# A language-model tower on eight Trainium2 cores: the last output of the token attention inside the block stage, tables loaded ahead, factors in two parts

## The chip, the cores and the metric

The kernel runs on the eight cores of one Trainium2 chip, four to a die. Each of four sequences of 512 tokens is shared by two cores: both compute the early stages of their sequence in full, and from the block on each keeps half of the rows. No data passes between cores. The metric is the device time of the slowest core in microseconds (us).

## What is computed

```python
enc = one_hot(token_ids) + sinusoidal_pe                     # 512 x 512 per sequence
for wq, wk in 4 layers:                                      # token stage
    sims = causal(enc @ wq @ (enc @ wk).T / sqrt(128)); enc = softmax(sims) @ enc
h = enc
h = h + attention(layernorm(h))      # 16 heads of 32, 2 kv heads, rope, biases, @ wo
h = h + ffn(layernorm(h))            # the "block", below
# ffn(x): u = rmsnorm(x, ln1); q, k, v = u @ wq, u @ wk, u @ wv   (16 heads of 128, 4 kv)
#   q, k = rope(rmsnorm(q)), rope(rmsnorm(k)); x1 = x + softmax(causal(q k)) v @ wo
#   t = rmsnorm(x1, ln2); top 2 of 8 experts by sigmoid; x1 + sum of silu(t wg) * (t wu) @ wd
```

Everything is float32. Each factor of a product is split into an upper part (rounded to fp32r) and a lower part (the rest), and `product` issues three matmuls: lower times upper, upper times lower, upper times upper.

## The kernel before

The program is a row of blocks, one per stage. In a block each engine runs its own list of instructions in order, with waits on semaphores between them; at the end of a block all engines meet at a barrier. The stages are the token stage (`token_stage`, 0 to 104 us), attention (`attention_stage`, 105 to 230 us), the block's projections (`block_project`, 230 to 300 us), the block's attention (`block_attend`, 300 to 388 us) and the experts (`experts`, from 388 us). Queries of a tile (128 rows) and heads are units; loops called `slots` run over slots, and in slot s each engine does one step for several units at different depths of the pipeline.

**Token stage.** SP loads the ids, a table of column numbers (`iota`), the positions of tile 0, the first layer's weights, then ident, mask and share behind one semaphore `const_ready` (L153), the other positions, the other weights and those of attention. DVE makes tile j of H by comparing ids with `iota` (`encode`, L346). ACT rounds the first layer's weights (L288) and DVE subtracts (L354); PE waits for all of ident, mask and share (L188) before its first transposes (L194), and projects tile 0 (L204, printed as L70 to L72, where `product` is).

**Attention.** A unit is one head of one tile, 64 in all; slot s does scores s (L609), mask and maximum on DVE (L757), exponential on ACT (L699), transposes (L615), and every fourth slot the product with V (L626). While tile j's heads run, tile j + 1 is projected (L585, L725, `project`). After a tile's last product its output is sent: POOL widens 1/den (L562), PE turns it (L634), ACT copies it (L688), DVE multiplies (L777), ACT rounds (L705), POOL subtracts (L566), PE multiplies with Wo (L641), DVE adds to H (L780) and takes mean and variance (L782). For the last tile all of this stands after the last slot. Last in the stage ACT takes the square root of the variances (L805). The weights of the block are rounded and split meanwhile (`BlockWeights`).

**Block projections.** An order written out by hand (`steps`, L941) is followed by all engines. Four tiles of keys and values and two slots of own queries are projected. Slot 0 holds a mix of tiles 0 and 1, slot 1 of tiles 3 and 2 (one of each pair, by `share`), chosen on DVE (`choose`, L1090). Before: own rows, their norms and transposes (`x`), the four tiles' norms, the factors of all rows (reciprocals of deviations, `factors`, L1102), the queries of slot 0, of slot 1, then keys and values of tiles 0 to 3. The tables ln1, norm, cos and sin are loaded at the stage's start (L977). Six banks of PSUM take the projections in turn, two the transposes.

**Block attention.** Units are 32 heads of own rows, pairs share a product with V. In the slot of a pair's product ACT copies its result's upper part (L1353) and DVE makes the lower part (L1392); the output product (L1322) reads both two slots later. The first slots also split Wo (L1357, L1397). Last come the squares of the new rows (L1366) and a square root (L1368).

**Experts.** The second expert's weights are loaded from the block's start on; `select` (L1627) picks experts, ACT runs Silu.

## Time and profile before

| | us |
|---|---|
| median of 3 runs | 481.2 (479.97 to 482.71) |
| the profiled execution | 478.19 |
| its spans, by core | 471.3 to 475.6 |
| granted TensorE clock, by core | 0.921 to 0.935 |
| busy PE / PEld / DVE / ACT / POOL | 384.7 / 325.4 / 279.3 / 237.1 / 159.8 |
| matmuls, DMA packets, MB moved | 2496, 25061, 33.30 |

Times of the trace are those of core 5, counted from its first instruction. PE is the matmul part of TensorE, PEld its weight loads, DVE is VectorE, ACT ScalarE, POOL GpSimd, SPq the queue on which SyncE issues DMAs. A matmul's duration in a row overlaps with the next one's, so the step between starts is what one costs.

### The profile page before, as it was taken

Reading aid. Unit: us, or ns where it says so; the run is one execution under the profiler, and the core shown is the slowest. Engines: PE = TensorE matmul, PEld = TensorE weight load, DVE = VectorE, ACT = ScalarE, POOL = GpSimd, SP = SyncE. Lnnn points to the kernel's source line nnn. Section 1 sums busy time; section 2 is a strip of 40 time slices with the busy share of each in tenths; the row PEclk is TensorE's granted clock in tenths of the full one; section 3 lists DMA queues with packets and bytes.
Section 4 is the critical chain, followed back from the end, with each engine's and each line's share of the span. In section 5 each row is a group of like instructions: output and inputs, shape, how many; then the busy total and the mean of one; then the engine's idle time right before and its main releaser. Section 6 shows DMA issues by size and latency. Waiting matters only on the chain. (4 is left out here: it accounts for less than half of the span.)

```text
span 475.4 us, 7382 instructions; the slowest of 8 cores (471.3 to 475.6 us)
## 1 busy us (share of the span) xinstructions
PE 384.7 (81%) x2496; PEld 325.4 (68%) x2496; DVE 279.3 (59%) x668; ACT 237.1 (50%) x547; POOL 159.8 (34%) x128
## 2 busy tenths in 40 slices
PE   0699999767487789796299997677799959989995
PEld 0588988656375667674178785566688849879993
DVE  2655555634747778873555685677766444942432
ACT  2477775423657585964023444687455342463510
POOL 0365663001334243343003131232222100788750
PEclk9999999997568998998679999789999977999998
DMA  8910000009600000000440000493000029764001
GB/s 214 299 41 1 1 1 0 1 6 324 203 1 1 2 0 1 3 1 1 87 112 0 2 2 0 133 250 131 2 0 1 1 65 282 241 204 142 1 0 44
DMA packets 25061, 33.30 MB, mean 70 GB/s; under 512 B 4672, under 2 KB 15168, under 8 KB 24896
## 3 DMA queue, kind: packets, MB, share of 16 engines
q1 hardware_dynamic: 25024, 32.83, 23.3%
q8 instruction: 20, 0.33, 0.3%
q14 instruction: 17, 0.14, 0.1%
HBM read 32.30 MB, written 0.52 MB: 69 GB/s over the span
## 5 line engine op out<-in xcount | busy, mean ns | idle before, releaser
L757 DVE CUSTOM_DVE_ANT_0 at_Pr<-at_S_bank,all_mask 128x128 f32<-128x128 f32 (+3 forms) x64 | 30.7, 487 | 29.2 <-PE at_S_bank L609 29.0
L886 POOL TENSOR_TENSOR bw_W_l<-bw_W_in,bw_W_h 128x1024 fp32r<-128x1024 f32 x12 | 28.4, 2370 | 41.7 <-DVE bw_W_h L882 41.7
L1286 POOL TENSOR_SCALAR ba_Pr<-ba_Pr,ba_rden 128x256 f32<-128x256 f32 (+1 forms) x32 | 21.4, 670 | 57.5 <-DVE ba_rden L1389 57.5
L699 ACT ACTIVATE at_Pr<-at_Pr,at_least 128x128 f32<-128x128 f32 (+3 forms) x64 | 35.9, 562 | 8.8 <-DVE at_least L757 8.4
L165 POOL TENSOR_TENSOR tok_E_l<-all_H,tok_E_h 128x512 fp32r<-128x512 f32 x16 | 21.3, 1334 | 43.6 <-ACT tok_E_h L325 24.6
L1343 ACT ACTIVATE ba_Pr<-ba_Pr,ba_least 128x256 f32<-128x256 f32 (+1 forms) x32 | 19.7, 617 | 24.0 <-DVE ba_least L1379 23.8
L615 PE MATMUL at_T_bank<-all_ident,at_Pr 128*128 128x128 f32 x160 | 29.6, 286 | 1.9 <-ACT at_Pr L699 1.2
L1475 POOL TENSOR_TENSOR ew_W_l<-ew_W_in,ew_W_h 128x2048 fp32r<-128x2048 f32 x6 | 27.7, 4624 | 8.6 <-ACT ew_W_h L1465 8.6
L1480 POOL TENSOR_TENSOR ew_Wd_l<-ew_Wd_in,ew_Wd_h 128x1024 fp32r<-128x1024 f32 x7 | 17.4, 2488 | 31.0 <-ACT ew_Wd_h L1470 31.0
L70 PE MATMUL bp_bank<-bw_W_h,bp_XT_l 128*128 128x512 f32 x64 | 26.6, 415 | 0.6 <-DVE bp_XT_l L1147 0.6
L609 PE MATMUL at_S_bank<-at_K_s,at_Q_s 128*128 128x128 f32 (+3 forms) x64 | 25.3, 406 | 1.6 <-DVE at_least L757 1.4
L72 PE MATMUL bp_bank<-bw_W_h,bp_XT_h 128*128 128x512 f32 x64 | 25.7, 402 | 0.0
L71 PE MATMUL bp_bank<-bw_W_l,bp_XT_h 128*128 128x512 f32 x64 | 25.7, 401 | 0.0
L1301 PE MATMUL ba_T_bank<-all_ident,ba_Pr 128*128 128x128 f32 x96 | 16.7, 284 | 9.7 <-DVE ba_PT_l L1384 9.5
L615 PEld LDWEIGHTS at_T_bank<-all_ident,at_Pr 128*128 128x128 f32 x160 | 20.6, 145 | 5.3 <-ACT at_Pr L699 2.1
L996 POOL TENSOR_TENSOR bp_rs<-bp_q_raw,bp_sin 128x128 f32<-128x128 f32 x16 | 8.5, 559 | 44.9 <-DVE bp_q_raw L1175 42.7
L1602 ACT CAST ex_A_h<-ex_hidden 128x512 fp32r<-128x512 f32 x8 | 5.0, 620 | 37.2 <-PE ex_Y_bank L72 25.5
L70 PE MATMUL ex_G_bank<-ex_X_h,ew_W_l 128*128 128x256 f32 x64 | 19.9, 311 | 4.1 <-POOL ew_W_l L1475 2.7
L70 PE MATMUL ft_Q_bank<-tok_W_h,tok_ET_l 128*128 128x256 f32 x64 | 20.1, 314 | 3.3 <-issue 2.4
L1379 DVE CUSTOM_DVE_ANT_0 ba_Pr<-ba_S_bank,sm_mask 128x256 f32<-128x256 f32 (+1 forms) x32 | 17.7, 554 | 7.5 <-PE ba_S_bank L72 7.2
L553 POOL TENSOR_TENSOR at_rs<-at_raw,aw_sin 128x288 f32<-128x288 f32 x8 | 6.2, 798 | 45.8 <-DVE at_raw L735 45.8
L1301 PEld LDWEIGHTS ba_T_bank<-all_ident,ba_Pr 128*128 128x128 f32 x96 | 11.6, 144 | 14.4 <-issue 11.9
(270 smaller groups left out, 1357.9 us busy)
## 6 DMA issues: line engine op xcount, KB each, us to landing
bw_W_in<-in_blk_w SPq DMA_DIRECT2D x6, 1024.0 KB, 12.4
bw_W_in<-in_blk_wo SPq DMA_DIRECT2D x8, 512.0 KB, 10.0
ew_W_in<-in_wg SPq DMA_DIRECT2D x8, 512.0 KB, 7.9
ew_W_in<-in_wu SPq DMA_DIRECT2D x8, 512.0 KB, 9.0
ew_Wd_in<-in_wd SPq DMA_DIRECT2D x8, 512.0 KB, 9.8
tok_W_in<-in_tok_w SPq DMA_DIRECT2D x1, 1536.0 KB, 14.4
aw_W_in<-in_attn_w SPq DMA_DIRECT2D x1, 1280.0 KB, 17.3
bp_norm<-in_blk_norm SPq DMA_DIRECT2D x1, 1280.0 KB, 10.1
```

What stands on the lines that cost most here:

```text
L70: pe.matmul(out, a_l, b_h, start=start, stop=False)
L71: pe.matmul(out, a_h, b_l, start=False, stop=False)
L72: return pe.matmul(out, a_h, b_h, start=False, stop=stop)
L165: pool.tensor_tensor(E_l[level % 2][:, j], H[:, j], E_h[level % 2][:, j].bitcast(F32), ALU.subtract).then_inc(enc_lo, 1)
L609: pe.matmul(S_bank[w % 2][:, 0:n], Q_s[:, w % RING], K_s[:, h // G, 0:n], start=True, stop=True).then_inc(s_done, 1)
L615: mm = pe.transpose(T_bank[w % 2][:, bass.ts(k, P)], Pr[w % NP][:, bass.ts(k, P)], ident[:])
L699: act.activation(Pr[s % NP][:, 0:n], Pr[s % NP][:, 0:n], ACT.Exp, bias=least[:, one], scale=-1.0, accum_out=den[:, j % 2, h:h + 1])\
L757: dve.tensor_tensor_reduce(out=Pr[s % NP][:, 0:n], in0=S_bank[s % 2][:, 0:n], in1=mask[:, SEQ - n:SEQ], scale=-SCALE, scalar=-MASKED, op0= ...
L886: pool.tensor_tensor(self.piece(self.W_l, i), self.piece(self.W_in, i), self.piece(self.W_h, i).bitcast(F32), ALU.subtract).then_inc(self. ...
L1286: pool.tensor_scalar(Pr[w % NP][:, 0:n], Pr[w % NP][:, 0:n], rden[:, one], 1.0, ALU.mult, ALU.mult).then_inc(p_norm, 1)
L1301: mm = pe.transpose(T_bank[w % 2][:, bass.ts(k, P)], Pr[w % NP][:, bass.ts(k, P)], ident[:])
L1475: engine.tensor_tensor(lo[:], raw[:], hi[:].bitcast(F32), ALU.subtract).then_inc(self.lo, 1)
```

## The change

1. *Start.* `iota`, a difference table `ahead`, ident and mask are made in the core: POOL counts, DVE compares. The first weights are issued from ACT's queue, the splits of them (W_h, W_l) stand in slot 0 behind the turned rows, in two halves, and encodes of tiles 1 to 3 each stand at the end of the slot before their use. `share` is loaded late.
2. *Deviations.* Sqrt and a reciprocal become Ln and Exp with scale -0.5, in attention, the block and before the experts. The set with both functions is loaded by hand at the start, Silu and the set by hand in the experts.
3. *Tables ahead.* Six loads (ln1, the keys' norm, cos, sin; 0.9 MB) go into the place of attention's raw weights after its last input projection. In slot 46 DVE normalises tile 0 for the block, in slot 48 PE turns it, ACT and DVE split it. The queries' norm is loaded after the last output product.
4. *The last output.* Attention ends with its last product with V. Multiply, rounding, lower part, output product, addition and moments of tile 3 stand in the block's steps, beside keys and values of tiles 0 and 1.
5. *Factors in two parts*, for tiles 0 to 2 and for tile 3; keys and values of tiles 0 and 1 come first, then queries of slots 0 and 1, then tiles 2 and 3.
6. *Late O copy.* In the block's attention the pair's upper and lower parts are made one slot later, ACT's behind the exponential and ahead of the copy of turned probabilities.

```diff
@@ token_stage
-            sp.dma_start(iota[:], iota_dram).then_inc(in_tabs, 16)
             sp.dma_start(H[:, 0], pos_dram[0:P]).then_inc(in_pos[0], 16)
-            sp.dma_start(W_in[:, 0:1], w_view[:, 0:1]).then_inc(w_in[0], 16)
-            load_const(sp)
...
+            load_share(sp)
             weights.load(sp)
...
+            pool.iota(iota[:], [[1, D]], base=0, channel_multiplier=0, allow_small_or_imprecise_dtypes=True).then_inc(counted, 1)
+            pool.iota(ahead[:], [[1, P]], base=0, channel_multiplier=-1, allow_small_or_imprecise_dtypes=True).then_inc(counted, 1)
...
+            act.dma_start(W_in[:, 0:1], ...).then_inc(w_in[0], 16)
+            act.preload_act_table_set(LN_AND_EXP)
...
+                if s == 0:
+                    act.wait_ge(w_in[0], 16)
+                    for i in range(2):
+                        act.copy(W_h[:, 0, bass.ts(i, HALF)], W_in[:, 0, bass.ts(i, HALF)]).then_inc(w_hi, 1)
...
+            dve.wait_ge(counted, 2)
+            dve.tensor_scalar(ident[:], ahead[:], 0.0, None, ALU.is_equal).then_inc(ident_ok, 1)
+            dve.tensor_scalar(mask[:, SEQ - P:], ahead[:], 0.0, MASKED, ALU.is_gt, ALU.mult).then_inc(mask_ok, 1)
@@ attention_stage
+    AHEAD_NORM, AHEAD_TURN = U - HQ - 2, U - HQ
-            for s in range(FIRST - HQ, U + APPLY + ADD + 1):
+            for s in range(FIRST - HQ, U + APPLY):
...
             blk.load(sp)
+            sp.wait_ge(proj_done, QT)
+            ahead.load(sp)
...
+                if s == AHEAD_NORM:
+                    dve.wait_ge(ahead.loaded, ahead.LOADS)
+                    dve.wait_ge(st_hi, 2 * QT)
+                    dve.wait_ge(st_lo, QT)
+                    dve.scalar_tensor_tensor(out=XN, in0=H[:, 0], scalar=moments_out.mv[:, 0, 0:1], in1=ahead.ln1, op0=ALU.subtract, op1=ALU.mult).then_inc(ahead.normed, 1)
@@ Moments
-        act.activation(self.std[:], self.mv[:, :, 1], ACT.Sqrt, bias=eps).then_inc(self.std_ok, 1)
+        act.activation(self.log[:, some], self.mv[:, some, 1], ACT.Ln, bias=eps).then_inc(self.log_ok, 1)
+        act.wait_ge(self.log_ok, calls)
+        act.activation(self.rstd[:, some], self.log[:, some], ACT.Exp, scale=-0.5).then_inc(self.rstd_ok, 1)
@@ block_project
+        steps = [("deal", 0, 0), ("mean", 0, 0), ("norm", OF_TILE(1), 0), ("own", 0, 0), ("norm", 0, 0), ("factors", 0, 0),
+                 ("kv", 0, 0), ("x", OF_TILE(1), 0), ("send", 0, 0), ("x", 0, 0), ("mean", 1, 0), ("own", 1, 0), ("norm", 1, 0),
+                 ("kv", 1, 0), ("x", 1, 0), ("factors", 1, 0), ("norm", OF_TILE(2), 0), ("k_rope", 0, 0),
+                 *by_heads("queries", 0, (0, 1)), ("k", 0, 0), ("k_rope", 1, 0), ("queries", 0, 2), ("norm", OF_TILE(3), 0), ("queries", 0, 3), ("k", 1, 0),
+                 ("q_norm", 0, 0), *by_heads("q_rope", 0), ("x", OF_TILE(2), 0),
+                 *by_heads("queries", 1, (0, 1)), ("q", 0, 0), ("queries", 1, 2), ("q", 0, 1), ("q", 0, 2), ("queries", 1, 3), ("q", 0, 3),
+                 ("x", OF_TILE(3), 0), ("q_norm", 1, 0), *by_heads("q_rope", 1),
+                 ("kv", 2, 0), *by_heads("q", 1, (0, 1)), ("k_rope", 2, 0),
+                 ("kv", 3, 0), ("q", 1, 2), ("k", 2, 0), ("q", 1, 3), ("k_rope", 3, 0), ("k", 3, 0)]
...
             masks.load(sp)
+            sp.wait_ge(wo_done, 1)
+            sp.dma_start(norm_q[:], norm_dram[0:NQ].partition_broadcast(P)).then_inc(norm_in, 16)
@@ block_attend, ACT
+                if (f := pair_at(s - 1)) is not None:
+                    act.wait_ge(pv_done, f + 1)
+                    act.wait_ge(wo_done, max(PAIR * (f - PAIRS + 1), 0))
+                    act.copy(O_h[f % PAIRS][:], O_bank[f % PAIRS][:, 0:PAIR * P]).then_inc(o_hi, 1)
                 if 0 <= s - TURN < U:
...
-                if (f := pair_at(s)) is not None:
...
@@ block_attend, DVE
-                if (f := pair_at(s)) is not None:
+                if (f := pair_at(s - 1)) is not None:
```

## Rows read from the trace of the kernel before

**Rows 1.** Busy time by window: window, length, PE, PEld, DVE, ACT, POOL, PEclk, DMA, GB/s.

```profile
26.00:100.00 74.00, 69.70 (x451) 60.93 (x450) 43.55 (x108) 45.73 (x109) 32.75 (x23) 1.00 0.01 2
...
220.30:239.70 19.40, 6.42 (x24) 4.80 (x20) 7.88 (x16) 3.34 (x5) 1.26 (x1) 0.65 0.37 99
...
239.70:297.00 57.30, 53.19 (x252) 43.26 (x252) 38.40 (x86) 21.42 (x51) 11.97 (x24) 0.97 0.03 9
```

**Rows 2.** Timeline of the start: start, duration, engine, line, operation, idle before it.

```profile
6.08 0.75 DVE L349 SCALAR_TENSOR_TENSOR all_H<-tok_iota,tok_ids_f,all_H 128x512 f32<-128x512 f32 x1 [3.51 <-DMA all_H<-in_pos]
...
9.33 1.04 ACT L288 CAST tok_W_h<-tok_W_in 128x1024 fp32r<-128x1024 f32 x1 [7.31 <-DMA tok_W_in<-in_tok_w]
...
10.39 1.12 PE L194 MATMUL tok_X_bank<-all_ident,all_H 128*128 128x128 f32 x4 [10.39 <-DMA all_share<-in_share]
10.40 1.23 DVE L354 TENSOR_TENSOR tok_W_l<-tok_W_in,tok_W_h 128x1024 fp32r<-128x1024 f32 x1 [3.58 <-ACT tok_W_h L288]
...
11.04 1.71 POOL L165 TENSOR_TENSOR tok_E_l<-all_H,tok_E_h 128x512 fp32r<-128x512 f32 x1 [10.60 <-ACT tok_E_h L293]
...
11.55 1.75 DVE L349 SCALAR_TENSOR_TENSOR all_H<-tok_iota,tok_ids_f,all_H 128x512 f32<-128x512 f32 x1
...
14.00 0.55 PE L70 MATMUL ft_Q_bank<-tok_W_h,tok_ET_l 128*128 128x256 f32 x1 [2.49 <-issue]
```

**Rows 3.** Timeline of ScalarE: table loads at attention's start and before the experts.

```profile
117.87 1.28 ACT L699 ACT_TABLE_LOAD   x1
...
119.16 0.40 ACT L699 ACTIVATE at_Pr<-at_Pr,at_least 128x128 f32<-128x128 f32 x1
...
386.29 1.28 ACT L1368 ACT_TABLE_LOAD   x1
```

**Rows 4.** Attention: its window, then the timeline of last input projection and slot 47.

```profile
116.00:220.40 104.40, 81.08 (x718) 63.12 (x718) 73.59 (x214) 68.23 (x195) 39.16 (x25) 0.90 0.12 38
...
169.69 0.28 PE L72 MATMUL ft_Y_bank<-aw_W_h,at_XT_h 128*128 128x128 f32 x1
...
190.47 0.69 DVE L882 CAST bw_W_h<-bw_W_in 128x1024 fp32r<-128x1024 f32 x1
```

**Rows 5.** Timeline from attention's last product to the block's first projection.

```profile
220.39 0.69 DVE L777 TENSOR_TENSOR at_spread<-at_O_bank,at_spread 128x512 f32<-128x512 f32 x1 [2.44 <-PE at_O_bank L626]
...
223.19 0.79 PE L70 MATMUL ft_Y_bank<-aw_Wo_h,at_XT_l 128*128 128x512 f32 x1 [2.87 <-POOL at_XT_l L566]
223.78 0.63 PE L71 MATMUL ft_Y_bank<-aw_Wo_l,at_XT_h 128*128 128x512 f32 x1
224.21 0.63 PE L72 MATMUL ft_Y_bank<-aw_Wo_h,at_XT_h 128*128 128x512 f32 x1
...
226.99 0.40 PE L71 MATMUL ft_Y_bank<-aw_Wo_l,at_XT_h 128*128 128x512 f32 x1
227.22 0.40 PE L72 MATMUL ft_Y_bank<-aw_Wo_h,at_XT_h 128*128 128x512 f32 x1
...
229.90 0.34 SPq L977 DMA_DIRECT2D bp_ln<-in_ln  x1
...
236.33 1.42 DVE L1140 SCALAR_TENSOR_TENSOR bp_XN<-or_H,bp_few,bp_ln 128x512 f32<-128x512 f32 x2 [2.52 <-DMA bp_ln<-in_ln]
...
239.74 0.77 PE L70 MATMUL bp_bank<-bw_W_h,bp_XT_l 128*128 128x512 f32 x1 [0.64 <-DVE bp_XT_l L1147]
```

**Rows 6.** Timeline: normalised heads in the block's projections; its attention's first score.

```profile
255.39 2.73 DVE L1175 SCALAR_TENSOR_TENSOR bp_q_raw<-bp_bank,bp_qinv,bp_norm 128x512 f32<-128x512 f32 x4
...
300.54 0.55 PE L70 MATMUL ba_S_bank<-ow_K_h,bw_W_l 128*128 128x256 f32 x1 [1.67 <-PEq L902]
```

**Rows 7.** Block attention: two windows, and the timeline of one lower part.

```profile
310.00:320.00 10.00, 7.67 (x34) 6.97 (x34) 8.43 (x22) 7.54 (x18) 3.70 (x4) 0.66 0.95 255
...
350.00:360.00 10.00, 10.00 (x65) 8.79 (x64) 6.83 (x19) 5.51 (x14) 2.58 (x5) 1.00 0.00 0
...
320.21 0.42 DVE L1392 TENSOR_TENSOR ba_O_l<-ba_O_bank,ba_O_h 128x256 fp32r<-128x256 f32 x1 [0.80 <-ACT ba_O_h L1353]
```

More of the change, by code:

```diff
@@ L401, in _, with attention_stage @@
             slots(slot)
-def attention_stage(nc, H, const, eps, eps_ok, weights, moments, moments_out, first, blk):
+def attention_stage(nc, H, const, weights, moments, moments_out, first, blk, ahead):
     HQ, HKV, DH = A_HQ, A_HKV, A_DH
@@ L417, in attention_stage @@
     SCALE = DH ** -0.5
-    ident, mask, const_ready = const
+    ident, mask, _, _ = const
     TURN, APPLY = 3, 5
@@ L643, in out, with turn_ahead @@
                     mm.then_inc(wo_done, 1)
+            def turn_ahead():
+                pe.wait_ge(ahead.normed, 1)
+                pe.wait_ge(biased, 3 * QT)
+                for t in range(DT):
+                    mm = pe.transpose(Q_bank[:, bass.ts(t, P)], XN[:, bass.ts(t, P)], ident[:])
+                mm.then_inc(ahead.x_done, 1)
             def slot(s):
@@ L886, in lower, with block_project @@
         pool.tensor_tensor(self.piece(self.W_l, i), self.piece(self.W_in, i), self.piece(self.W_h, i).bitcast(F32), ALU.subtract).then_inc(self.lo, 1)
-def block_project(nc, H, const, eps, moments, blk, own, ln1_dram, norm_dram, cos_dram, sin_dram, cosq_dram, sinq_dram, share, masks):
+def block_project(nc, H, const, eps, eps_ok, moments, blk, own, ahead, unsent, norm_dram, share, share_in, masks):
     HQ, HKV, DH, RD = B_HQ, B_HKV, B_DH, B_RD
@@ L950, in block_project @@
+        norms = [n for what, n, _ in steps if what == "norm"]
+        turns = [OF_TILE(0), *(n for what, n, _ in steps if what == "x")]
         x_uses = [u for u in steps if u[0] in ("x", "q", "k")]
@@ L1057, in _, with squares @@
         def _(act):
+            last_square = None
+            def squares(bank, to, done, count):
+                nonlocal last_square
+                if last_square:
+                    act.wait_ge(*last_square)
+                act.activation(square[:], bank, ACT.Square, accum_out=to).then_inc(done, 1)
+                last_square = done, count
             for what, n, i in steps:
                 one = slice(n, n + 1)
+                if what == "deal":
+                    O_h, _ = unsent.O
+                    act.wait_ge(o_norm, 1)
+                    act.copy(O_h[:].rearrange("p g n -> p (g n)"), unsent.spread[:]).then_inc(o_hi, 1)
                 if what == "factors":
-                    act.wait_ge(squared, 2)
-                    act.activation(xstd[:], ratio[:], ACT.Sqrt, bias=eps[:, 1:2]).then_inc(xstd_ok, 1)
-                    act.wait_ge(x_ok, SLOTS)
+                    some = slice(PARTS[n][0], PARTS[n][-1] + 1)
+                    moments.invert(act, eps[:, 0:1], eps_ok, PARTS[n], n + 1)
+                    act.wait_ge(squared, 2 * (n + 1))
+                    act.activation(xlog[:, some], ratio[:, some], ACT.Ln, bias=eps[:, 1:2]).then_inc(x_log, 1)
+                    act.wait_ge(x_log, n + 1)
+                    act.activation(xinv[:, some], xlog[:, some], ACT.Exp, scale=-0.5).then_inc(x_inv, 1)
                 if what in ("x", "q", "k"):
@@ L1071, in _ @@
                     act.wait_ge(k_done, n + 1)
[L1072 to L1073 removed]
+                    squares(bank_of(what, n, 0)[:], ssk[:, one], k_sum, n + 1)
+                    act.wait_ge(few_ok, 5 * (2 if n == LAST else 1))
                     act.wait_ge(k_sum, n + 1)
[L1075 removed]
+                    act.activation(klog[:, one], ssk[:, one], ACT.Ln, bias=eps[:, 1:2], scale=few[:, SLOTS + n, OF_KEYS:OF_KEYS + 1]).then_inc(k_log, 1)
+                    act.wait_ge(k_log, n + 1)
+                    act.activation(kroot[:, one], klog[:, one], ACT.Exp, scale=-0.5).then_inc(k_root, 1)
                     act.wait_ge(v_done, n + 1)
@@ L1367, in _ @@
             act.wait_ge(ew.squared, SLOTS)
-            act.activation(ew.std[:], ew.ssx[:], ACT.Sqrt, bias=eps[:, 1:2], scale=1.0 / D).then_inc(ew.std_ok, 1)
+            act.activation(ew.log[:], ew.ssx[:], ACT.Ln, bias=eps[:, 1:2], scale=1.0 / D).then_inc(ew.log_ok, 1)
+            act.wait_ge(ew.log_ok, 1)
+            act.activation(ew.rstd[:], ew.log[:], ACT.Exp, scale=-0.5).then_inc(ew.rstd_ok, 1)
         @block.vector
@@ L1596, in _ @@
             for e in range(E):
+                if e < 2:
+                    act.preload_act_table(ACT.Silu)
                 act.wait_ge(g_done, e + 1)
```

333 lines of the change are left out of this document (196 added, 137 removed).

## Prediction, made before the changed kernel ran

> **What bounds the kernel now.** I read the table of windows first, because the stages have different limits. From 26 to 100 us (token stage) PE is busy 94% of the time, from 239.7 to 297 (block projection) 93% [rows 1], and in the second half of the block's attention 100% [rows 7]. There only removed PE work or a better clock would help. Then I looked for stretches in which PE has nothing to do, with the timeline around each. There are four: the first 14 us [rows 2]; attention, with PE at 81.08 of 104.4 us [rows 4]; the bridge between the last score work of attention and the block's first projection, 19.4 us with PE busy for 6.42 at a granted clock of 0.65 [rows 1]; and the hand-over to the experts [rows 3]. The bridge is a pure chain: the last apply product of attention releases the multiply (220.39), then rounding, lower part, output product (from 223.19 to 227.6), addition and moments, barrier (SP's first issue at 229.90), choice of own rows, a wait for the ln1 table (DVE 2.52 us idle, until 236.33), transposes, first projection at 239.74 [rows 5]. No other work stands in it, so what the change puts there is worth its whole length on PE.
>
> **The sum, part by part.** It is made against the profiled execution, 478.2 us (its slowest core's span 475.6 and 2.6 around it); the median of the runs shown is 481.2, 3.0 more, which I add at the end.
>
> *Start.* Before, project(0) starts at 14.00. H's first tile is complete at 6.83 (6.08 + 0.75), yet PE's first transposes wait until 10.39 for the tables behind one semaphore (ident, mask, share), the weights land at 9.33, and the lower part of the weights (1.23) runs ahead of another encode (1.75) on DVE, with the turned rows' lower part after both [rows 2]. After: ident and mask are made in the core (POOL counts, DVE compares), so transposes follow encode(0) at once. I put the position tile at 5.8 (before: 6.08, behind another 256 KB), hence encode to 6.55, transposes to 7.7 (1.12), upper copy to 8.35. The weights are issued 1.4 us earlier (ScalarE's queue, not fourth on SP), which I put at 8.3 for landing. ACT copies halves (1.04/2), DVE does the turned rows (0.7) and then half the weights (1.23/2): project(0) at 9.8, 4.2 earlier. Encodes 2 and 3 now stand behind a slot's work instead of ahead of it; an encode beside POOL's subtraction took 1.75 instead of 0.75 [rows 2], so 0.4 is given back in slots 1 and 2. Net **-3.8**. No row shows a count by POOL. POOL's 128x512 subtraction takes 1.71 [rows 2]; two of them from 0.8 end at 4.2 and hide behind the position tile. Ends: if counting takes 7 us, the start gains 1.5 less; if the weights land at 7.5, 0.8 more.
>
> *Tables of ScalarE.* Ln and Exp replace Sqrt and share a set with Exp, so switches vanish. Only those on a chain count. The load at 117.87 stood between ready masks and the first exponential, which begins 0.01 after it [rows 3]: -1.28, of which I take **-1.2**, as PE had other transposes to do. The load at 386.29 is bare between the last squares and the deviation, with the barrier and DVE's normalisation behind it [rows 3]: -1.28 and -0.2 for a reciprocal that goes, +0.4 for a second activation and its semaphore, **-1.1**; this also moves the experts' weight loads, which wait for that barrier. The loads at the end of the token and attention stages and ahead of the block's first exponential lie beside other waits or in the bridge: 0. The hand-loaded Silu and Exp sets of the experts stand where the automatic ones stood: 0. The Trainium skill (ScalarE: Activation LUTs, What ACT_TABLE_LOAD costs) gives a load a drain of about 1.4 us beside its 1.28. By that, the two would give 2.8 us more. The rows leave 0.01 us between load and activation and show no drain, so the sum doesn't use it.
>
> *Attention.* Tile 0 of the block is normalised (DVE), turned (PE), and split (ACT, DVE) in slots 46 to 49. By the multiply, a wide cast and the q_raw group, a 128x512 step costs DVE about 0.7 [rows 4 to 6], so 1.4 in all; PE 0.5. Over attention DVE was busy for 73.59 and PE for 81.08 of 104.4 [rows 4], neither full: between 0 and 2.2, I take **+1.3**, near the upper end since mask, exponential and transpose form one loop. Its six loads are issued after the last input projection (169.69, ends at 170) and are needed at about 190.5, beside the wide cast of slot 47 [rows 4]. In the bridge ln1 took 6.4 from issue to use [rows 5]; six of them would have 20. SP has nothing else behind this wait. Hidden.
>
> *Bridge and projection.* Now keys and values of tile 0 follow the barrier directly; multiply, copy, POOL's lower part run beside them (2.8 us from 220.39 to 223.19, against two projections of 2.7 each at full clock), and the output product is simply in PE's order. Its addition, moments, second own choice and norm (about 5 us on DVE) run beside keys and values of tile 1. So the 13.0 us of idle PE (19.40 - 6.42) [rows 1] go: -13.0. Second, the clock: the twelve output matmuls took 4.4 us (223.19 to 227.6) where the steady step of 0.23 (226.99 to 227.22) gives 2.7; the eight transposes after the tables, and the first eight projection matmuls from 239.74, also ran at the low level of 1.2 GHz, at about 0.43 a step (223.78 to 224.21) [rows 5]. Together about 4.3 us; one such patch of 1.3 should stay, as PE is sparse in attention's last slots: -3.0. Third, tile 0's transposes are gone from here, -0.5. Against that, new idle: barrier 0.35; PE waits for tile 1's lower part 0.6 (DVE has multiply, two norms, own choice and factors ahead of it, 8 us, with the first tile's keys and values behind them); first turned keys 0.5 (k_rope 0 behind factors on DVE); heads of slot 1 1.3, as they now stand one keys-values pair earlier and the chain q_norm, four q_raw (2.73 together [rows 6]), ropes is no shorter; some 0.4 around slot 0's heads. That is +3.2. The tail, in which PE waits for the last keys to be turned until the block's attention starts at 300.54 [rows 6], keeps its length: the key buffer is no longer waited for, but another group of transposes follows: -0.2. Sum **-13.5**, between -9 (each wait on DVE doubled, no gain in clock beyond one patch) and -16 (no new waits). The norm table of queries is loaded after the output product, some 9 us in, and is needed 30 us in; SP's masks are ahead of it: 0.
>
> *Late O copy.* DVE sat idle 0.80 ahead of O_l, waiting for ACT's copy [rows 7]; it now asks for it one slot later, behind the exponential, where by the same steps 0.5 remain. That counts only in the first half, where DVE carries Wo's lower parts: 0.3 in each of four pairs: **-1.0**, between -3 and +1. PE wants O_l one slot after that, and at 100% busy PE has no stall from it [rows 7].
>
> Total: -3.8 - 1.2 - 1.1 + 1.3 - 13.5 - 1.0 = -19.3; 478.2 becomes 458.9, and on the median **461.9 us**.
>
> **Rivals.** *The vector chain bounds the bridge.* Pieces stand in DVE's order in front of what PE needs: own choice and factors ahead of the first keys and the turned tile 1. If shared work with POOL stretches them, as the encode grew from 0.75 to 1.75, the new waits are 8 instead of 3.2 and the start loses 1: 468. For it: tiny operations in a row with a semaphore each. Against: two projections of cover. Chance 0.17.
>
> *The clock doesn't hold: slower.* The new stretch gives all eight cores some 60 us of PE without a pause. If the granted clock fell to 1.2 GHz there, each of 204 matmuls of 512 columns would take 0.43 instead of 0.23: +41 us, and 503 us; it decides once more than half of these run low (19.3/0.2 = 97 matmuls). For it: 310 to 320 us was granted only 0.66 with PE at 7.67 of 10 [rows 7]. Against it: the dense rows are the fast ones, 350 to 360 at 10.00 busy and clock 1.00 [rows 7], 239.7 to 297 at 0.97 [rows 1]. Chance 0.04. The Trainium skill (TensorE: Matmul & The Clock Gate, Part 1) says that dense matmuls on three or more cores of a die are held at 13/16 of the clock. By that the same 204 steps would cost an estimated 11 us more and the forecast would be 473. The trace doesn't agree: 350 to 360 reads 10.00 busy at 1.00 on each of the eight cores, of which one row stands [rows 7].
>
> *Tables late.* DVE waits in slot 46 for six loads, and mask, exponential and PE queue behind it. It decides when they land after 190.5; 19 us later it eats everything: 481, no change. Only 0.9 MB are moved when no other transfer is under way: 0.03.
>
> *More.* Waits in the bridge vanish and the late copy gives 3: below 455, 0.06. The forecast itself: 0.70.
>
> **Numbers.** Range 455 to 469: it takes in the bounds of bridge (-16 to -9), start and late copy, and most of the first rival. A measurement of this kernel tells 0.5% (2.4 us) from no change. Faster 0.93, same 0.03 (tables), slower 0.04 (clock).
>
> **What would show it.** PE's first projection near 9.8 us; no table load near the start of attention's exponentials; DVE without a DMA wait at slot 46; keys and values directly behind attention's last apply product, with under 5 us of idle in the 25 us that follow, and the whole from that product (220.3) to block attention's first score (300.54) about 66.5 us instead of 80; O_l with less idle ahead. Wrong if PE shows gaps for DVE of over 2 us there, or if the token stage's first slots eat the earlier start.

## The result, and the profile after

The changed kernel takes 460.53 us (median of 4 runs, 459.93 to 461.2) against 480.93 (4 runs, 479.97 to 482.71) of the kernel before: a ratio of 0.9572, 95% interval 0.9539 to 0.9605. The forecast was 461.9, in a range of 455 to 469. In some executions, whatever the kernel, the cores of one die run at a lower clock and take some per cent longer; medians and ratios here leave them out. The profiled execution took 459.93 us where the sum had come to 458.9; the spans of its cores are 452.0 to 458.1 us (before 471.3 to 475.6). Busy times (core 0 in both) are PE 382.0, PEld 323.0, DVE 279.4, ACT 233.8, POOL 163.9: all near those of before, so what went is idle time and low clock.

The sum came out, its terms did not all do so. I cut both traces at seven instructions that both kernels have, on all eight cores, and took the mean length of each piece, in us:

| piece, up to | before | after | difference | forecast |
|---|---|---|---|---|
| first centred tile of attention's input (DVE, at_raw) | 105.44 | 104.55 | -0.89 | -3.8 |
| attention's first exponential (ACT, at_Pr) | 13.95 | 12.64 | -1.31 | -1.2 |
| attention's last apply product (PE, at_O_bank) | 100.11 | 100.62 | +0.51 | +1.3 |
| block attention's first score (PE, ba_S_bank) | 80.41 | 65.93 | -14.48 | -13.5 |
| last addition to the own rows (DVE, or_X) | 83.04 | 81.66 | -1.38 | -1.0 |
| experts' first turned tile (DVE, ex_X_l) | 6.12 | 4.79 | -1.33 | -1.1 |
| router's first step (DVE, grow) | 12.95 | 13.50 | +0.55 | 0 |
| end | 71.32 | 71.39 | +0.07 | 0 |

The pieces sum to 473.34 and 455.09, a mean span shorter by 18.25. The times below are those of core 6, the slowest. First the windows, with the columns of [rows 1]:

```profile
26.00:100.00 74.00, 69.60 (x447) 60.71 (x446) 42.11 (x105) 43.66 (x104) 34.68 (x24) 1.00 0.00 1
218.00:283.00 65.00, 56.93 (x272) 45.23 (x272) 47.04 (x102) 25.80 (x66) 13.25 (x25) 0.97 0.07 23
...
310.00:320.00 10.00, 4.95 (x20) 3.82 (x19) 3.83 (x12) 4.95 (x9) 1.87 (x2) 0.85 0.02 5
350.00:360.00 10.00, 9.64 (x65) 8.27 (x64) 6.26 (x19) 5.86 (x14) 2.78 (x4) 1.00 0.01 2
```

The second line holds what was bridge and projections before. There the same stretch was this one, of the kernel before, core 5:

```profile
220.30:300.50 80.20, 60.67 (x280) 48.72 (x276) 47.69 (x104) 25.35 (x56) 13.23 (x25) 0.88 0.11 30
```

PE's idle time in it fell from 80.20 - 60.67 = 19.5 to 65.00 - 56.93 = 8.1 us, and its busy time by 3.7, with the granted clock up from 0.88 to 0.97. The third line after, 310 to 320, has PE busy for half of the time only; nothing in the prediction stands for that. Now the timeline of the kernel after (start, duration, engine, line, operation, idle before it), the start first; it answers to [rows 2]:

```profile
6.50 0.75 DVE L361 SCALAR_TENSOR_TENSOR all_H<-tok_iota,tok_ids_f,all_H 128x512 f32<-128x512 f32 x1 [3.82 <-DMA all_H<-in_pos]
7.35 1.08 PE L199 MATMUL tok_X_bank<-all_ident,all_H 128*128 128x128 f32 x4 [7.35 <-DVE all_H L361]
...
10.53 0.55 PE L73 MATMUL ft_Q_bank<-tok_W_h,tok_ET_l 128*128 128x256 f32 x1 [2.09 <-DVE tok_W_l L384]
...
16.06 0.42 PE L74 MATMUL ft_Q_bank<-tok_W_l,tok_ET_h 128*128 128x256 f32 x1
16.28 0.42 PE L75 MATMUL ft_Q_bank<-tok_W_h,tok_ET_h 128*128 128x256 f32 x1
...
26.61 1.29 POOL L170 TENSOR_TENSOR tok_E_l<-all_H,tok_E_h 128x512 fp32r<-128x512 f32 x1 [2.75 <-ACT tok_E_h L300]
27.85 2.39 POOL L174 TENSOR_TENSOR tok_W_l<-tok_W_in,tok_W_h 128x1024 fp32r<-128x1024 f32 x1
...
30.30 0.39 PE L73 MATMUL ft_Q_bank<-tok_W_h,tok_ET_l 128*128 128x256 f32 x1 [0.35 <-POOL tok_W_l L174]
```

The first projection is at 10.53 instead of 14.00. But the second one runs its steps at 0.22 us (16.06 to 16.28), where before, core 5, they were at 0.12:

```profile
19.37 0.28 PE L71 MATMUL ft_Q_bank<-tok_W_l,tok_ET_h 128*128 128x256 f32 x1
19.49 0.28 PE L72 MATMUL ft_Q_bank<-tok_W_h,tok_ET_h 128*128 128x256 f32 x1
```

Next the kernel after from attention to the bridge's end; it answers to [rows 3 to 6]:

```profile
116.75 0.40 ACT L730 ACTIVATE at_Pr<-at_Pr,at_least 128x128 f32<-128x128 f32 x1
...
186.68 0.74 DVE L799 SCALAR_TENSOR_TENSOR at_raw<-all_H,ma_mv,aw_W_in 128x512 f32<-128x512 f32 x1
...
218.33 0.69 DVE L1261 TENSOR_TENSOR at_spread<-at_O_bank,at_spread 128x512 f32<-128x512 f32 x1 [2.75 <-PEq L459]
218.48 0.47 PE L73 MATMUL bp_bank<-bw_W_h,aw_W_h 128*128 128x512 f32 x1 [0.51 <-PEq L459]
...
224.51 0.48 PE L73 MATMUL ft_Y_bank<-aw_Wo_h,at_XT_l 128*128 128x512 f32 x1
...
228.27 0.50 PE L73 MATMUL bp_bank<-bw_W_h,bp_XT_l 128*128 128x512 f32 x1 [0.31 <-DVE bp_XT_l L1282]
...
280.29 1.11 PE L1147 MATMUL bp_bank<-all_ident,bp_k_raw 128*128 128x128 f32 x4 [2.19 <-DVE bp_k_raw L1317]
...
283.07 0.55 PE L73 MATMUL ba_S_bank<-ow_K_h,bw_W_l 128*128 128x256 f32 x1 [1.67 <-PEq L977]
```

No table load stands ahead of the exponential. DVE's normalisation in slot 46 (186.68) has no wait for a DMA. PE's first projection (218.48) starts with the multiply (218.33), the output product (224.51) waits for nothing, and tile 1's turned rows cost PE 0.31 us.

What the prediction had not seen is in the block's attention. On core 6 after, in slots 14 and 15:

```profile
313.11 1.90 ACT L1599 CAST ew_W_h<-ew_W_in 128x2048 fp32r<-128x2048 f32 x1 [3.57 <-DMA ew_Wd_in<-in_wd]
314.91 1.04 ACT L1604 CAST ew_Wd_h<-ew_Wd_in 128x1024 fp32r<-128x1024 f32 x1
...
316.36 0.35 ACT L1479 CAST ba_O_h<-ba_O_bank 128x256 fp32r<-128x256 f32 x1
...
316.74 0.42 DVE L1525 TENSOR_TENSOR ba_O_l<-ba_O_bank,ba_O_h 128x256 fp32r<-128x256 f32 x1 [6.13 <-ACT ba_O_h L1479]
...
317.31 0.77 PE L73 MATMUL ba_Y_bank<-bw_W_h,ba_O_l 128*128 128x512 f32 x1 [5.05 <-DVE ba_O_l L1525]
```

ScalarE waits 3.57 us for expert 0's weights, and the copy of a pair's output, which is now issued one slot later, stands behind these casts. VectorE waits for it 6.13 us and PE 5.05. Core 5 waits 2.42 us for the same weights, core 0 0.22, the others 0.14 at most; but the casts alone delay the copy too, and on these six cores VectorE waits 2.46 to 2.79 us for it there. The block's attention took 84.2 and 83.4 us on cores 6 and 5, and 80.6 to 81.3 on the other six; before it was 82.8 to 83.0 on seven cores and 84.3 on core 5.

### The profile page after: what moved, and what is told of

Same layout as the page of the kernel before. It is cut to its first block and busy times, and to the rows that moved or that the text cites. A ratio compares the mean times of both kernels' runs of the same rounds, so it can differ in the third digit from the quotient of the medians.

```text
span 457.9 us, 7401 instructions; the slowest of 8 cores (452.0 to 458.1 us)
## 1 busy us (share of the span) xinstructions
PE 382.0 (83%) x2496; PEld 323.0 (71%) x2496; DVE 279.4 (61%) x670; ACT 233.8 (51%) x557; POOL 163.9 (36%) x130
## 5 line engine op out<-in xcount | busy, mean ns | idle before, releaser
L1417 POOL TENSOR_SCALAR ba_Pr<-ba_Pr,ba_rden 128x256 f32<-128x256 f32 (+1 forms) x32 | 25.3, 791 | 53.0 <-DVE ba_rden L1522 53.0
L1474 ACT ACTIVATE ba_Pr<-ba_Pr,ba_least 128x256 f32<-128x256 f32 (+1 forms) x32 | 19.7, 616 | 24.5 <-DVE ba_least L1512 24.3
L633 PE MATMUL at_T_bank<-all_ident,at_Pr 128*128 128x128 f32 x160 | 29.2, 283 | 0.9 <-DVE at_PT L791 0.6
L1614 POOL TENSOR_TENSOR ew_Wd_l<-ew_Wd_in,ew_Wd_h 128x1024 fp32r<-128x1024 f32 x7 | 17.4, 2491 | 29.2 <-ACT ew_Wd_h L1604 29.2
L1512 DVE CUSTOM_DVE_ANT_0 ba_Pr<-ba_S_bank,sm_mask 128x256 f32<-128x256 f32 (+1 forms) x32 | 17.7, 553 | 11.1 <-PE ba_S_bank L75 10.9
L378 DVE TENSOR_TENSOR tok_ET_l<-tok_X_bank,tok_ET_h 128x512 fp32r<-128x512 f32 x17 | 11.8, 691 | 13.6 <-ACT tok_ET_h L310 13.6
L724 ACT COPY at_PT<-at_T_bank 128x128 f32<-128x128 f32 (+3 forms) x32 | 13.5, 421 | 12.7 <-PE at_T_bank L633 12.5
L74 PE MATMUL ex_G_bank<-ex_X_l,ew_W_h 128*128 128x256 f32 x64 | 19.4, 303 | 0.0
L75 PE MATMUL ex_G_bank<-ex_X_h,ew_W_h 128*128 128x256 f32 x64 | 19.3, 301 | 0.0
```

What stands on the lines that cost most here:

```text
L74: pe.matmul(out, a_h, b_l, start=False, stop=False)
L75: return pe.matmul(out, a_h, b_h, start=False, stop=stop)
L633: mm = pe.transpose(T_bank[w % 2][:, bass.ts(k, P)], Pr[w % NP][:, bass.ts(k, P)], ident[:])
L1417: pool.tensor_scalar(Pr[w % NP][:, 0:n], Pr[w % NP][:, 0:n], rden[:, one], 1.0, ALU.mult, ALU.mult).then_inc(p_norm, 1)
```

## The experiments

Each kernel is the changed one with the edit shown, timed beside the kernel before, whose median was 479.78 to 479.89 in all of them. The pieces of the table above, mean of the eight cores in us (F: to the first centred tile, A: to the last apply product, B: to block attention's first score, C: the block's attention, D: to the experts' first tile, E: to the end), and the median and ratio of the timed runs:

| kernel | F | A | B | C | D | E | median | ratio, 95% interval |
|---|---|---|---|---|---|---|---|---|
| before | 105.4 | 114.1 | 80.4 | 83.0 | 6.1 | 84.3 | 480.93 | 1 |
| after | 104.6 | 113.3 | 65.9 | 81.7 | 4.8 | 84.9 | 460.53 | 0.957 (0.954 to 0.961) |
| early_O | 104.5 | 112.8 | 66.1 | 86.7 | 4.5 | 84.9 | 465.74 | 0.971 (0.968 to 0.974) |
| own_slot | 104.5 | 113.4 | 65.8 | 83.3 | 4.5 | 85.2 | 461.86 | 0.962 (0.959 to 0.965) |
| expert17 | 105.1 | 113.6 | 65.8 | 80.3 | 4.7 | 84.5 | 459.92 | 0.958 (0.956 to 0.960) |
| own_slot17 | 104.3 | 113.5 | 65.9 | 83.9 | 4.8 | 84.4 | 462.13 | 0.962 (0.960 to 0.965) |
| send_first | 104.6 | 113.3 | 70.3 | 82.5 | 4.9 | 84.9 | 465.69 | 0.970 (0.967 to 0.974) |
| loads_back | 105.1 | 114.9 | 66.1 | 81.3 | 6.0 | 85.1 | 464.18 | 0.967 (0.964 to 0.970) |
| encodes | 104.0 | 112.8 | 66.1 | 81.9 | 4.7 | 84.9 | 459.31 | 0.959 (0.956 to 0.962) |
| warm | 103.0 | 112.8 | 66.1 | 82.0 | 4.7 | 84.5 | 457.48 | 0.954 (0.951 to 0.956) |
| pos_first | 103.4 | 113.1 | 65.9 | 81.8 | 4.8 | 85.1 | 459.19 | 0.957 (0.954 to 0.960) |
| best | 101.4 | 113.1 | 66.0 | 80.2 | 4.8 | 84.3 | 454.21 | 0.945 (0.943 to 0.948) |
| best_hold | 100.9 | 113.3 | 66.0 | 80.1 | 4.9 | 84.1 | 454.01 | 0.945 (0.942 to 0.947) |

A piece is read from one profiled execution, the median from 5 or 6 runs; where an edit touches one piece, that piece says what it is worth, and the median whether it reaches the end.

### The late O copy: early_O, own_slot, expert17, own_slot17

**early_O**, ScalarE's part (VectorE's condition is pair_at(s) too):

```diff
-                if (f := pair_at(s - 1)) is not None:
...
                     act.copy(own.Wo_h[:, w], own.Wo_in[:, w]).then_inc(w_hi, 1)
+                if (f := pair_at(s)) is not None:
+                    act.wait_ge(pv_done, f + 1)
+                    act.wait_ge(wo_done, max(PAIR * (f - PAIRS + 1), 0))
+                    act.copy(O_h[f % PAIRS][:], O_bank[f % PAIRS][:, 0:PAIR * P]).then_inc(o_hi, 1)
```

> The changed kernel with only the late O copy undone: ScalarE's copy of a pair's output and VectorE's lower part stand in the pair's own slot again, ahead of the casts of expert 0's weights in slot 14. The prediction's theory (the late copy spares VectorE 0.3 us in each of four pairs): slower by 1.0, 461.5 us. The rival, formed on the trace after: in slots 14 and 15 the late copy stands behind casts that wait up to 3.57 us for expert 0's weights, and PE's output product waits for it; undone, VectorE's wait of 6.13 us for the copy at 316.7 is gone and the time is 458 to 459.5 us, most on the cores that show the DMA wait.

5.2 us slower than after, more than either theory. The edit was not the exact undo that its expectation calls it: in the kernel before, the copy stands ahead of the cast of Wo's part, here behind it. That alone is what it shows: with a cast of 1.04 us ahead of the copy, VectorE's wait is 1.74 us (core 6, early_O), and the stage takes 86.7 us.

```profile
300.11 0.42 DVE L1525 TENSOR_TENSOR ba_O_l<-ba_O_bank,ba_O_h 128x256 fp32r<-128x256 f32 x1 [1.74 <-ACT ba_O_h L1488]
```

**own_slot** puts the same four lines ahead of that cast, as before:

```diff
+                if (f := pair_at(s)) is not None:
...
                 if 0 <= s - FIRST_PART < WO:
                     w = bass.ts(s - FIRST_PART, WH)
```

> The changed kernel with the late O copy undone exactly: copy and lower part of a pair in its own slot, ScalarE's copy ahead of the cast of Wo's part, as in the kernel before. Stage is the block's attention from its first score to the last addition. In the trace before it takes 82.8 us on seven of the eight cores, after 80.6 to 81.3 on the six that don't wait for expert 0's weights and 83.4 and 84.2 on the two that do. Theory (the late copy is worth 2 us, not the predicted 1.0, and gives 2.5 to 3.5 back where the weights come late): stage 82.8 on all cores, median 461.5 to 462.5 us. The prediction's size: 461.5. Rival (its value is that of the order against Wo's cast alone, or it is worth nothing): 460.5 or less.

The stage is 82.8 to 83.9 us, mean 83.3 (before 83.0), and the median 461.86, 1.3 more than after. So the rest of the change left this stage alone, and the late copy is its whole gain. Five cores are at 82.8 to 83.1, three at 83.8 or 83.9; what sets these three apart was not traced.

**expert17** leaves the late copy and moves the casts that it collides with:

```diff
-    EXPERT = 14
+    EXPERT = 17
```

> The changed kernel with the casts of expert 0's weights in slot 17 instead of 14, the late O copy kept. If the stall in slots 14 and 15 sits on the path: no wait for these weights on any core, PE busy over 9 of 10 us from 310 to 320, and 457.5 to 459 us. If the stall were only shifted idle time (PE makes it up behind), 460.5 us and no difference.

No core waits for the weights, the stage is 80.2 to 80.6 us on all eight, and PE is busy for 9.45 of 10 us from 312 to 322 (core 5). The median is only 0.6 below after, within what runs differ by: this profiled execution had its first encode at 6.4 to 10.6 us on different cores, and that start, not the stage, set its slowest core (below).

**own_slot17** is own_slot with the edit of expert17:

```diff
+                if (f := pair_at(s)) is not None:
...
-    EXPERT = 14
+    EXPERT = 17
```

> The changed kernel with the late O copy undone exactly and the casts of expert 0's weights in slot 17: with expert17 (late copy, slot 17) it prices the copy with no wait for these weights in either. The block's attention stage took 80.3 us in expert17 (mean of the cores). Theory (the copy is worth 2.5 us or more once the weights are out of the way): stage 83 us on all cores, 2.7 more than expert17, 462.5 us. Rival (the casts' place gives the gain, the copy little): stage 81 us, 460.5 us.

The stage is 83.9 us on every core, 3.6 more than expert17, and the median 2.2 more. This is not the price of the copy alone. Pairs end in every second slot: the copy stands in even slots when it is made at once, in odd ones when it is late. With the casts in slot 14 the copy made at once stands ahead of them and the late one behind; with the casts in slot 17 it is the other way round, and own_slot17 has the collision that expert17 has got rid of (320.59 below, against 319.81). So the copy is priced by own_slot against expert17, in neither of which it stands behind these casts: 82.8 to 83.1 on five cores against 80.2 to 80.6, some 2.5 us, 3.0 by the means (83.3 - 80.3). The two differ in the slot of the casts as well, and no run separates that. Where the late copy does stand behind the casts, 1.6 are left (83.3 - 81.7). How it works is seen on VectorE. Core 4 of own_slot17:

```profile
295.21 0.15 DVE L1522 RECIPROCAL ba_rden<-ba_den 128x1 f32<-128x1 f32 x1
296.15 0.42 DVE L1525 TENSOR_TENSOR ba_O_l<-ba_O_bank,ba_O_h 128x256 fp32r<-128x256 f32 x1 [0.79 <-ACT ba_O_h L1484]
...
298.31 0.15 DVE L1522 RECIPROCAL ba_rden<-ba_den 128x1 f32<-128x1 f32 x1
...
300.18 0.15 DVE L1522 RECIPROCAL ba_rden<-ba_den 128x1 f32<-128x1 f32 x1
...
320.59 0.42 DVE L1525 TENSOR_TENSOR ba_O_l<-ba_O_bank,ba_O_h 128x256 fp32r<-128x256 f32 x1 [3.24 <-ACT ba_O_h L1484]
```

and core 5 of expert17:

```profile
295.24 0.15 DVE L1522 RECIPROCAL ba_rden<-ba_den 128x1 f32<-128x1 f32 x1
...
297.11 0.15 DVE L1522 RECIPROCAL ba_rden<-ba_den 128x1 f32<-128x1 f32 x1
297.78 0.42 DVE L1525 TENSOR_TENSOR ba_O_l<-ba_O_bank,ba_O_h 128x256 fp32r<-128x256 f32 x1 [0.52 <-ACT ba_O_h L1479]
...
299.93 0.15 DVE L1522 RECIPROCAL ba_rden<-ba_den 128x1 f32<-128x1 f32 x1
...
319.81 0.42 DVE L1525 TENSOR_TENSOR ba_O_l<-ba_O_bank,ba_O_h 128x256 fp32r<-128x256 f32 x1 [0.48 <-ACT ba_O_h L1479]
```

Two slots take 4.97 us (295.21 to 300.18) and 4.69: 0.28 per pair, what the prediction had (0.3). From the first reciprocal of the stage to the thirteenth it is 24.3 against 22.3 us: 1.2 of the difference is the one long slot that comes later (3.10 - 1.87), the rest 0.28 a pair. The lead is still 2.05 at the seventeenth, and 3.3 at the nineteenth, behind the wait of 3.24 us; to the last one it is 71.15 against 68.15. So the casts account for 1.2 of the 3.6, and the lead from the copy, some 2.0 us, isn't given back in the half in which PE is busy throughout, as I had supposed. The rest of some 0.4 I didn't follow.

### The bridge: send_first

```diff
-                 ("kv", 0, 0), ("x", OF_TILE(1), 0), ("send", 0, 0), ("x", 0, 0), ...
+                 ("send", 0, 0), ("kv", 0, 0), ("x", OF_TILE(1), 0), ("x", 0, 0), ...
```

> The changed kernel with the attention's last output product ahead of the first keys and values in the order of all engines (VectorE's two norms, own choice and factors still ahead of its addition). The prediction's theory (that piece of chain is worth its whole length on PE when nothing stands beside it): PE idle 2.8 us between the last apply product and the output product, about 1.5 us of low clock behind it, some of it made up by shorter waits later: 463 to 465 us. Rival (VectorE bounds the bridge, so PE's order hardly matters): 460.5 to 461.5.

5.2 us slower, just above the range given. The piece B grew by 4.4. Core 0 first, the start of the output product:

```profile
225.08 0.47 PE L73 MATMUL ft_Y_bank<-aw_Wo_h,at_XT_l 128*128 128x512 f32 x1 [3.26 <-POOL at_XT_l L1076]
225.39 0.39 PE L74 MATMUL ft_Y_bank<-aw_Wo_l,at_XT_h 128*128 128x512 f32 x1
225.62 0.40 PE L75 MATMUL ft_Y_bank<-aw_Wo_h,at_XT_h 128*128 128x512 f32 x1
```

and the same on core 1:

```profile
221.77 0.63 PE L74 MATMUL ft_Y_bank<-aw_Wo_l,at_XT_h 128*128 128x512 f32 x1
222.20 0.63 PE L75 MATMUL ft_Y_bank<-aw_Wo_h,at_XT_h 128*128 128x512 f32 x1
```

PE is idle for 3.26 us on both. Behind it the steps are 0.23 us at once on cores 0, 5, 6 and 7, but some seven of them take 0.43 on cores 1 to 4: the low clock that I had counted with 1.5. On cores 0, 5, 6 and 7 the piece B is 3.5 to 3.9 us longer than after, on cores 1 to 4 4.9 to 5.3. Idle time and low clock are thus nearly the whole of the 4.4. C is 0.8 longer too, with waits of up to 3.93 us for expert 0's weights on five cores. That the first keys and values stand beside the output's chain is worth 4.4 us, and the rival, by which this order hardly matters, falls.

### The tables: loads_back

```diff
                     act.wait_ge(rden_ok, max(j - 1, 0))
+                    if s == 0:
+                        act.preload_act_table_set(LN_AND_EXP)
...
             act.wait_ge(ew.squared, SLOTS)
+            act.preload_act_table_set(LN_AND_EXP)
```

> The changed kernel with one table load of ScalarE put back at each of the two places that the prediction priced: between ready mask and first exponential of attention, and between the last squares and the logarithm ahead of the experts (the same set is loaded again; its 1.28 us is what is wanted). Theory: 1.2 and 1.2 us, 462.9 us. Rival 1: one or both are absorbed, since PE has other work at the one place and expert weights are still landing at the other: 460.5 to 461.7. Rival 2 (a drain of 1.4 us beside each load, as the Trainium skill, ScalarE: Activation LUTs, What ACT_TABLE_LOAD costs, has it): 465.7; the theory above stands without it.

On core 7, the slowest of this run:

```profile
120.59 1.28 ACT L731 ACT_TABLE_LOAD   x1
121.88 0.40 ACT L732 ACTIVATE at_Pr<-at_Pr,at_least 128x128 f32<-128x128 f32 x1
...
371.35 1.28 ACT L1501 ACT_TABLE_LOAD   x1
372.65 0.30 ACT L1502 ACTIVATE ew_log<-ew_ssx,all_eps 128x2 f32<-128x2 f32 x1
```

The piece to attention's first exponential grew from 12.64 to 13.93 us and that ahead of the experts from 4.79 to 5.97: 1.29 and 1.18, as predicted, and the activation follows its load by 0.01 and 0.02 us, with no drain beside it. The Trainium skill (ScalarE: Activation LUTs, What ACT_TABLE_LOAD costs) gives a switch to a different set a drain of some 1.4 us beside the load. Here the same set is loaded again, and the two pieces show no drain; the real switches that the change removed didn't show one either, as these pieces had become shorter by 1.31 and 1.33. The median rose by 3.65, 1.2 more than the two pieces, and stands above the theory's 462.9 and below the 465.7 with drains. In this execution the first encode came at 8.9 to 10.2 us on cores 1, 2, 4 and 7, and the piece F is 0.6 longer; whether that explains the rest is open.

### The start: warm, pos_first, encodes

After, the first encode starts at 6.20 to 8.85 us (mean 7.69; before 6.08 to 6.72, mean 6.37), the first projection at 10.23 to 12.88 (mean 11.72; before 14.14), and the second one runs at the low clock on cores 0, 1 and 6, at the full one on the others. Three edits take this apart.

**warm**, with pe.transpose(T_bank[:, 0:P], ident[:], ident[:]) n times in warm(n):

```diff
+                if s < 1:
+                    warm(20)
                 if s < U:
                     transposes(s)
+                if s < 1:
+                    warm(8)
...
                     turn_rows(s - PROJECT)
+                if s == 1:
+                    warm(3)
```

> The changed kernel with transposes of the identity into an unused bank where PE is idle at the start: 20 ahead of the first transposes, 8 behind them, 3 in slot 1. Theory: what ate the earlier start is the clock; PE's steps in the second projection took 0.21 us on cores 0, 1 and 6 (0.12 on the others), and 0.21 in the first one on all. With PE kept busy both run at the full clock: slots 0 and 1 of 5.15 and 5.74 us become about 4.0 each on core 6, 2.9 us less, 457.6 us. Rival: the steps stay at 0.21 whatever PE does before them, or the transposes delay the first projection: 460.5 or up to 1 more.

3.0 us less. On core 6:

```profile
12.82 0.42 PE L74 MATMUL ft_Q_bank<-tok_W_l,tok_ET_h 128*128 128x256 f32 x1
13.04 0.39 PE L75 MATMUL ft_Q_bank<-tok_W_h,tok_ET_h 128*128 128x256 f32 x1
...
13.75 0.28 PE L74 MATMUL ft_Q_bank<-tok_W_l,tok_ET_h 128*128 128x256 f32 x1
13.87 0.28 PE L75 MATMUL ft_Q_bank<-tok_W_h,tok_ET_h 128*128 128x256 f32 x1
...
16.96 0.28 PE L74 MATMUL ft_Q_bank<-tok_W_l,tok_ET_h 128*128 128x256 f32 x1
17.08 0.28 PE L75 MATMUL ft_Q_bank<-tok_W_h,tok_ET_h 128*128 128x256 f32 x1
```

The steps go from 0.22 to 0.12 within the first projection, and the second one is at 0.12 on all eight cores. The mean of F fell by 1.6, slots 0 and 1 from 5.15 and 5.74 to 4.27 and 4.11 us on core 6; since after the low clock hits some cores only, the slowest core gains more than the mean. The edit adds nothing but transposes in idle time of PE, so it is what PE did before that set the clock in these slots.

**pos_first**:

```diff
-            sp.dma_start(H[:, 0], pos_dram[0:P]).then_inc(in_pos[0], 16)
...
+            act.dma_start(H[:, 0], pos_dram[0:P]).then_inc(in_pos[0], 16)
             act.dma_start(W_in[:, 0:1], ...).then_inc(w_in[0], 16)
```

> The changed kernel with the first position tile issued by ScalarE's queue ahead of the first weights, 0.43 us earlier than now from SyncE. After, the first encode starts at 6.2 to 8.85 us (mean of the cores 7.4), before at 6.08 to 6.72. Theory (the weights of 512 KB, issued 0.43 us ahead of the position tile, delay it): first encode at 6.2 to 6.8 on all cores, some 1 us less, 459.5 us. Rival (the eight cores' reads compete whatever the order within a core, or the weights now come late and PE's first projection waits for them): spread as now, 460.5 or more.

The first encode starts at 3.9 to 4.6 us on every core, much earlier than expected, and its spread is gone. Core 6:

```profile
3.91 0.75 DVE L361 SCALAR_TENSOR_TENSOR all_H<-tok_iota,tok_ids_f,all_H 128x512 f32<-128x512 f32 x1 [0.54 <-DMA all_H<-in_pos]
...
8.73 1.29 DVE L384 TENSOR_TENSOR tok_W_l<-tok_W_in,tok_W_h 128x512 fp32r<-128x512 f32 x2 [1.53 <-ACT tok_W_h L314]
```

Now the weights are last, and the first projection starts at 9.56 to 10.89 us (after: 10.23 to 12.88). The second one is at the low clock on cores 0, 1, 2 and 4 here. The tile has changed its queue and its place in the order at once, and this run doesn't tell the two apart. F falls by 1.2, the median by 1.3, not clearly more than the runs differ by.

**encodes**, with the same lists for ScalarE's rounding ({0: (0,), 1: (1,), 2: (2, 3)}):

```diff
-                if s + 1 < QT:
-                    encode(s + 1)
+                for j in {0: (1,), 1: (2, 3)}.get(s, ()):
+                    encode(j)
```

> The changed kernel with the encode of tile 3 back in slot 1, behind that of tile 2 (and its rounding in slot 2), instead of slot 2. Theory: the late encode puts POOL's lower part of tile 3 (1.29 us) ahead of layer 1's weights (2.39 us), for whose end at 30.24 PE waits at 30.30; with it back, PE's fifth projection starts 0.6 us earlier and the time is 459.9 us. Rival: two encodes in a row on VectorE hold up slot 1's other work and nothing is gained, 460.5 or 0.5 more.

From the start of the fourth projection to that of the fifth it is 4.37 us instead of 4.97, on all eight cores, as it was before the change; this is the 0.6 that the row of POOL at 27.85 to 30.24 had promised. F is 0.6 shorter and the median 1.2; by the ratio it is no different from after.

### Together: best, best_hold

**best** is warm (with 9, 18 and 3 transposes), pos_first, encodes and expert17:

```diff
-    EXPERT = 14
+    EXPERT = 17
...
+                    warm(9)
...
+                    warm(18)
```

> The changed kernel with what the runs found together: first position tile first, on ScalarE's queue; transposes of the identity where PE is idle at the start (9, 18 and 3); encode of tile 3 in slot 1; casts of expert 0's weights in slot 17. If their gains add (warm 3.0, encodes 0.6 of it seen in the stage, the first position tile 1.2, slot 17 1.4 in the stage's mean): 455 to 456 us. If the first weights, landing at 8 to 9 us, now bound the start, warm and the position tile share one gain: 456 to 457.5.

Its spans are 447.5 to 452.3 us: 1.4% below after by the medians, and the intervals of the two ratios lie apart (0.943 to 0.948 against 0.954 to 0.961). The median is 0.8 below the lower of the two expected ranges, so the gains at least add. F is 101.4, 3.1 below after and 4.0 below before. That is near the -3.8 of the prediction by other means: with added transposes and another order of loads, and with the first projection at 10.2 to 11.1 us, not at 9.8. Window 310 to 320 of its core 0:

```profile
310.00:320.00 10.00, 9.46 (x55) 7.72 (x54) 5.58 (x22) 8.03 (x20) 2.83 (x5) 1.00 0.00 1
```

**best_hold** adds one wait on SyncE ahead of the later weights:

```diff
+            sp.wait_ge(w_in[0], 16)
             sp.dma_start(W_in[:, 1:], w_view[:, 1:]).then_inc(w_in[1], 16)
```

> As best, with SyncE holding the 1.5 MB of later weights back until the first 512 KB have landed. If the reads compete within a core, the first weights land about 1 us sooner (8 us instead of 9) and the time is 0.5 to 1 below best. Rival: the later weights (needed in slot 2, at some 19 us) or attention's weights come too late: above best by 1 or more.

The first projection starts at 9.68 to 10.40 us instead of 10.20 to 11.11, F is 0.5 shorter, and the medians don't differ (454.01 and 454.21).

## Why the prediction was right, and where it was not

**What bounds.** Right: the stretches named as bound by PE kept their length, and the bridge, in which PE had nothing to do, gave most of the gain.

**Start: -3.8 forecast, -0.9 measured (core mean).** This is the step that failed, in three places. I "put the position tile at 5.8", with less ahead of it on its queue; but the first weights (512 KB) are now issued ahead of it on another one, and its encode starts at 6.2 to 8.85. That its place in the issue of loads was the cause, pos_first shows. The first projection so came 2.4 earlier in the mean, not 4.2. Second, "project(0) at 9.8, 4.2 earlier" was taken over as a gain of the stage; but a patch of low clock is no part of the work that shifts with it. On three cores it moved into slot 1 whole and gave 1.6 us back there (5.7 instead of 4.1), which warm shows. The slot is also longer than before at the full clock (4.1 against 3.85 on every core), which no run takes apart; together slot 1 is 0.9 longer in the mean. Third, the 0.4 for the encodes that now stand later was looked for on VectorE, and the price was on POOL: tile 3's lower part stands ahead of layer 1's weights, and PE waits for them at 30.30. On core 6 the lead over core 5 of before shrank there from 1.58 to 0.97, and encodes brings these 0.6 back. The parts add up: 2.4 - 0.9 - 0.6 = 0.9. The prediction's last sentence had named the case, "if the token stage's first slots eat the earlier start", and the sum did not price it.

**Tables: -1.2 and -1.1 forecast, -1.31 and -1.33 measured.** Right, and loads_back confirms both prices in their pieces. What was missed lies behind the second: the piece up to the router's first step grew by 0.55. VectorE waits longer for the weights of expert 1 in it, by the lists of waits of after (core 6) and before (core 5): us in total, times, longest; in the mean of the cores it is 4.2 against 3.6. Why they don't land as much earlier was not tried.

```profile
DVE ew_W_h L1620 <- DMA ew_Wd_in<-in_wd: 5.5, 1, 5.5
```

```profile
DVE ew_W_h L1486 <- DMA ew_Wd_in<-in_wd: 3.8, 1, 3.8
```

**Attention: +1.3 forecast, +0.5 measured.** The four steps for tile 0 found room; the lower half of the bounds was nearer. The six loads were hidden, as forecast.

**Bridge and projections: -13.5 forecast, -14.5 measured.** On the two slowest cores idle time fell by 11.5 (19.53 to 8.07; forecast 13.0 - 3.2 + 0.2 = 10.0) and busy time by 3.7 (3.0 + 0.5). The "patch of low clock of 1.3 that should stay" did not: the first projection's steps are 0.23 from 218.79 on. On all eight cores these steps, and those of the output product, are at the full clock, where before the output product was at the low one on six cores and at the full one on cores 1 and 2. send_first shows that the place of the output product alone is worth 4.4 of the 14.5. The other parts (two sets of factors, tables ahead) were not tried one by one.

**Late O copy: -1.0 forecast, -1.4 measured, with two opposed parts.** The term was mis-sized, and a cost was missed. Where it meets no casts, the copy is worth 2.5 to 3.0 us (own_slot against expert17), where I had counted four times 0.3: 0.28 a pair was right, but the first long slot comes one slot later too, and some 0.5 more appear towards the stage's end. Against that, the copy was moved behind the casts of slot 14 in ScalarE's order. The prediction did not look at what the copy was moved past. On six cores this costs 0.3 to 1.1 us of the stage (80.6 to 81.3 against the 80.2 to 80.3 of most cores in expert17), on cores 5 and 6 3.2 and 4.0. And the copy itself brought slot 14 forward, from 28.2 us behind the first score (core 4, before) to 26.6 (core 4, after), while the weights, issued at the stage's start, had landed by 30.0 us on core 6 and 29.2 on core 5.

**Rivals.** Vector chain: no; the waits there were of the forecast size. Clock falling: no; 350 to 360 is granted 1.00 at 9.64 of 10, and the projections 0.97. Tables late: no DMA wait at 186.68. So the total of -18.3 in the profiled execution against -19.3 is a start that fell short by 2.9 and a piece before the router that grew by 0.55, partly made up by the bridge (1.0), attention (0.8), the copy (0.4) and the tables (0.3). That the median came within 1.4 of 461.9 is in part luck: the 3.0 that were added for it are 0.6 after (460.53 against 459.93), and this error of 2.4 runs against the 1.0 of the sum.
